# A three-stage perceiver layer: transposes moved from TensorE to the DMA queue, and the loop order laid out anew

### What does this kernel compute?

```python
x = x + xattn(layernorm(x), ctx, Wq, Wkv, Wo, bo)      # 16 heads of 64; softmax over the 256 rows of ctx
x = x + attn(layernorm(x), Wq2, Wk2, Wv2, gamma, beta) # 16 heads of 16; scores times |i-j|/s; layernorm of the output
x = x + ffn(layernorm(x), w1, conv_w, conv_b, w2)      # both layers with 8-bit rows and ternary weights,
                                                       # between them a depthwise convolution of 3 taps and silu
```

### Which lines change?

All transposes on TensorE but those of the silu output (F4) are replaced by transposing DMA transfers from SBUF to SBUF, issued on SyncE's queue. Such a transfer moves two-byte elements, so the split into halves now comes before it: for the probabilities ScalarE writes the high half (PH), GpSimd the low half (PL), and one transfer turns both (DT, 128 x 1024 elements). The same is done with the normalised rows of the three stages (nH, nL, nD), the probabilities of the self attention (AH, AL, AD, 128 x 2048) and the quantized hidden rows (F5, 128 x 1024). Buffers of the chain become deeper: four of E, two of prob, four of pT. The product with the reciprocal on GpSimd becomes two instructions with a scalar for each row. The quantization of the feed-forward weights moves to two places in pass 1. ORDER is a new order of the events.

```diff
+NE, NP, NT = 4, 2, 4
 ORDER = [
-    ("qp", 1, 1), ("qp", 1, 2),
-    ("S", 1), ("PV", 0), ("qp", 1, 3), ("CX", 3), ("T", 0), ("EX", 1), ("RC", 1),
-    ("S", 2), ("F1",), ("q", 2), ("EX", 2), ("out", 3), ("q", 3), ("RB",), ("PV", 1), ("X0",), ("RC", 2),
...
+    ("PV", -1), ("S", 1), ("qp", 1, 1), ("F1",), ("qp", 1, 2), ("CX", 3), ("qp", 1, 3), ("LX", 0), ("out", 3),
+    ("EX", 1), ("RC", 1), ("q", 2), ("PH", 0), ("PL", 0), ("F1a",), ("PH", 1), ("DT", 0), ("RB",), ("S", 2),
+    ("EX", 2), ("F1b",), ("PL", 1), ("nH", "F"), ("y", 0), ("y", 1), ("nL", "F"), ("A1",), ("S", 3), ("q", 3),
+    ("EX", 3), ("qp", 2, 0), ("LX", 1), ("RC", 2), ("DT", 1), ("nD", "F"), ("RC", 3), ("qp", 2, 1), ("qp", 2, 2),
+    ("qp", 2, 3), ("S", 4), ("S", 5), ("A1a",), ("PH", 2), ("PV", 0), ("PH", 3), ("nH", "A"), ("PL", 2), ("PL", 3),
...
+QUANTIZE = {
+    ("F4", 1, 1): [("WS", 3), ("WT", 3), ("WU", 3), ("LW", 4), ("W", 4)],
+    ("F6",): [("WS", 4), ("WT", 4), ("WU", 4)],
+}
...
         @block.sync
+                    elif k == "DT":
+                        sp.wait_ge(p_low, 16 * i + (e[1] + 1))
+                        sp.sem_inc(sp_passed, 1)
+                        if it.key != 0 or e[1] >= NT:
+                            sp.wait_ge(full, it.pv_full(e[1] - NT))
+                            sp.sem_inc(sp_passed, 1)
+                        sp.dma_start_transpose(pT[:, e[1] % NT].rearrange("p h t (j q) -> p (h t j) q", j=2),
+                                               prob[:, e[1] % NP].rearrange("p h t j k -> p (h t j k)")).then_inc(pT_in[e[1] % NT], 16)
...
         @block.gpsimd
             def scale(idx, slot):
                 pool.wait_ge(rden_done, idx + 1)
-                pool.tensor_tensor(E[:, slot], E[:, slot], rden[:, slot, :].unsqueeze(2).broadcast_to([P, 2, NK]),
-                                   ALU.mult).then_inc(scaled, 1)
+                pool.sem_inc(pool_passed, 1)
+                for j in range(2):
+                    last = pool.tensor_scalar(E[:, slot, :, j, :], E[:, slot, :, j, :], rden[:, slot, j:j + 1], 1.0, ALU.mult, ALU.mult)
+                last.then_inc(scaled, 1)
...
+                    elif k == "PL":
+                        pool.wait_ge(p_high, 16 * i + (e[1] + 1))
+                        flat = lambda t: t.rearrange("p t j k -> p (t j k)")
+                        pool.tensor_tensor(flat(prob[:, e[1] % NP, 1]), flat(E[:, e[1] % NE]), flat(prob[:, e[1] % NP, 0]),
+                                           ALU.subtract).then_inc(p_low, 1)
...
         @block.scalar
-                    elif k == "T":
-                        act.activation(pT_hi[:, e[1] % 2], two(bank[:]), ACT.Copy).then_inc(hi_ready, 1)
+                    elif k == "PH":
+                        act.wait_ge(scaled, 16 * i + (e[1] + 1))
+                        if it.key > 0 or e[1] >= NP:
+                            act.wait_ge(*pT_landed(i, e[1] - NP))
+                        flat = lambda t: t.rearrange("p t j k -> p (t j k)")
+                        act.activation(flat(prob[:, e[1] % NP, 0]), flat(E[:, e[1] % NE]), ACT.Copy).then_inc(p_high, 1)
...
         @block.vector
-                    elif k == "T":
-                        low(pT_lo[:, e[1] % 2], two(bank[:]), pT_hi[:, e[1] % 2]).then_inc(moved_d, 1)
...
         @block.tensor
-                    elif k == "T":
-                        s = e[1]
-                        pe.wait_ge(scaled, 16 * i + (s + 1))
-                        for kt in range(2):
-                            for j in range(2):
-                                last = pe.transpose(bank[:, kt * 256 + j * P:kt * 256 + (j + 1) * P], E[:, s % 2, j, kt * P:(kt + 1) * P], ident[:])
                     elif k == "PV":
...
+                        pe.wait_ge(*pT_landed(i, e[1]))
```

More of the change, by code:

```diff
@@ L123, in present @@
     k = e[0]
[L124 to L129, removed]
+    if k in STEP:
+        return 0 <= i + e[1] // STEPS < NG
     if k in ("qp", "q"):
         return cross and (e[1] < 4 or nxt)
+    if k in ("nH", "nL", "nD"):
+        return {"X": nxt, "A": prev, "F": ffn}[e[1]]
     if k in ("lnT", "X0", "X1", "X1a", "LX"):
@@ L148, in events @@
             out.append(e)
-            if e[0] == "T":
+            if e[0] == "DT":
                 out += WEIGHTS.get((i, e[1]), [])
+        elif i == 1:
+            out += QUANTIZE.get(e, [])
     return out
@@ L188, in n_moved_a, with _after, after_in @@
 def n_moved_a(e):
-    return {"EX": 1, "F4b": 2, "F5": 1}.get(e[0], 0)
+    return {"EX": 1, "F4b": 2}.get(e[0], 0)
+def _after(l, e):
+    return sum(n_full(x) for x in l[l.index(e) + 1:])
+AFTER_F6 = {2: _after(LISTS[2], ("F6",)), NG - 1: _after(LISTS[2], ("F6",)),
+            NG: _after(LISTS[NG - 1], ("F6",)), NG + 1: _after(LISTS[NG], ("F6",))}
+def after_in(key, e):
+    l = LISTS[{2: 2, NG - 1: 2, NG: NG - 1, NG + 1: NG}[key]]
+    return sum(n_full(x) for x in l[l.index(e) + 1:])
+AFTER_F3 = {k: after_in(k, ("F3", 3)) for k in (2, NG - 1, NG, NG + 1)}
 class Iteration:
@@ L224, in thru, with pv_full @@
         return self.before(f, sum(f(x) for x in self.events[:n + 1]))
+    def pv_full(self, k):
+        if ("PV", k) in self.events:
+            return self.thru(n_full, ("PV", k))
+        return self.thru_last(n_full, ("PV", k + STEPS))
     def bank(self, e):
@@ L252, in bank_free @@
         f = n_moved_a if freed_by_act(own) else n_moved_d
-        return f, it.thru(f, release_event(own))
+        return [(f, it.thru(f, release_event(own)))]
     if it.key < 0:
-        return None
+        return []
     found = {}
@@ L262, in bank_free @@
             found.setdefault(f, []).append(sum(f(y) for y in l[l.index(release_event(x)) + 1:]))
[L263 to L266, removed]
+    return [(f, it.before(f, -min(after))) for f, after in found.items()]
 def program(nc, x, ctx_n, ctx_t, wq, wkT, wv, wo, bo, w2q, w2k, w2v, gamma, beta, w1T, w2T, cw, cb, dist, out):
@@ L299, in program @@
         xh = an = xn = on = rows
-        xT_hi, xT_lo = sb("xT_hi", [P, KD, GT], F16), sb("xT_lo", [P, KD, GT], F16)
+        halves = sb("halves", [P, 2, 2, D], F16)
+        turned = {c: sb(f"turned{c}", [P, 2, 2, KD, P], F16) for c in "XAF"}
         qs = sb("qs", [P, 2, QH, GT], F16)
         qp_hi, qp_lo = sb("qp_hi", [P, 2, KD, GB, QH, S], F16), sb("qp_lo", [P, 2, KD, GB, QH, S], F16)
-        E = sb("E", [P, 2, 2, NK], F32)
-        nmax, den, rden = sb("nmax", [P, 2, 2], F32), sb("den", [P, 2, 2], F32), sb("rden", [P, 2, 2], F32)
-        pT_hi, pT_lo = sb("pT_hi", [P, 2, 2, QH * S], F16), sb("pT_lo", [P, 2, 2, QH * S], F16)
+        E = sb("E", [P, NE, 2, 2, P], F32)
+        nmax, den, rden = sb("nmax", [P, NE, 2], F32), sb("den", [P, NE, 2], F32), sb("rden", [P, NE, 2], F32)
+        prob = sb("prob", [P, NP, 2, 2, 2, P], F16)
+        pT = sb("pT", [P, NT, 2, 2, QH * S], F16)
         o_hi, o_lo = sb("o_hi", [P, 2, KD * QH, GT], F16), sb("o_lo", [P, 2, KD * QH, GT], F16)
@@ L358, in program @@
         x_in, xn_done, xres_in, xres_b = sem("x_in"), sem("xn_done"), sem("xres_in"), sem("xres_biased")
-        max_done, exp_done, rden_done, scaled = sem("max_done"), sem("exp_done"), sem("rden_done"), sem("scaled")
+        max_done, rden_done, scaled = sem("max_done"), sem("rden_done"), sem("scaled")
+        p_high, p_low, pT_in = sem("p_high"), sem("p_low"), [sem(f"pT_in{n}") for n in range(NT)]
+        sp_passed, pool_passed = sem("sp_passed"), sem("pool_passed")
         st_ready = {c: sem(f"stats_ready{c}") for c in "XAOF"}
@@ L362, in program @@
         steps_of = {c: sem(f"steps{c}") for c in "XAOF"}
+        rows_hi, rows_lo, rows_in = ({c: sem(f"{n}{c}") for c in "XAF"} for n in ("rows_hi", "rows_lo", "rows_turned"))
         padded, an_done, x1_beta = sem("padded"), sem("an_done"), sem("x1_beta")
@@ L374, in program, with pT_landed, nth, rows_read @@
         two = lambda t: t.rearrange("p (k t) -> p k t", k=2)
+        def pT_landed(i, k):
+            return pT_in[k % NT], 16 * (STEPS // NT) * i + 16 * (k // NT + 1)
+        def nth(it, c):
+            return {"X": it.i + 1 if it.key >= 0 else 0, "A": it.i - 1, "F": it.i - 2}[c]
+        def rows_read(it, c):
+            before = {"F": (), "A": (("F", -1), ("X", 1)), "X": (("A", 0), ("X", 1)), "O": (("X", 2), ("A", 0))}[c]
+            return next((rows_lo[p], it.i + n) for p, n in before
+                        if p == "X" and c != "O" or ("nL", p) in it.events)
+        def halves_read(it, c):
+            p = {"F": "X", "A": "F", "X": "A"}[c]
+            if c == "F" and it.key >= NG:
+                p = "A"
+            elif ("nD", p) not in it.events and c != "F":
+                p = "X"
+            return rows_in[p], 16 * {"F": it.i + (1 if p == "X" else -1), "A": it.i - 1 if p == "F" else it.i + 1,
+                                     "X": it.i if p == "A" else it.i + 1}[c]
         def iterations(eng, body):
@@ L411, in _, with next_blocks @@
                 sp.dma_start(dst[:], src).then_inc(small_in, 16)
```

(153 more changed lines are left out.)

85 lines of the change are left out of this document (41 added, 44 removed), and 52 rows, old and new, of tables (LAST, ORDER, WEIGHTS).

### What does the profiler show before the change?

How to read it: one execution, slowest core, us unless ns; L and a number is a source line. 1 busy time by engine, 2 the same in 40 slices (tenths; PEclk the granted TensorE clock), 3 DMA queues, 4 the chain that set the end, 5 groups by cost and what they waited for, 6 DMA issues and landing times.

```text
span 1620.9 us, 45468 instructions
## 1 busy us (share of the span) xinstructions
PE 1523.8 (94%) x16068; PEld 1318.5 (81%) x16068; DVE 1374.7 (85%) x2719; ACT 1195.2 (74%) x2684; POOL 703.5 (43%) x1134
## 2 busy tenths in 40 slices
PE   3889999999999999999999999999999999999843
PEld 2768788888988888888888888898888889888632
DVE  5768989898998989899898989889898989989564
ACT  4666677878777787878777787877778787877433
POOL 3224372734436272543636263453627354353320
PEclk9999999999999999999999999999999999999876
DMA  6221010101101010110102020110101011000000
GB/s 153 73 72 60 21 54 21 60 21 34 35 15 58 21 60 21 41 40 15 47 21 60 21 60 21 34 31 17 60 21 60 21 34 46 15 28 9 14 14 7
DMA packets 59696, 61.40 MB, mean 38 GB/s; under 512 B 5648, under 2 KB 56976, under 8 KB 59536
## 3 DMA queue, kind: packets, MB, share of 16 engines
q1 hardware_dynamic: 59536, 58.92, 12.5%
HBM read 50.51 MB, written 4.19 MB: 34 GB/s over the span
## 4 chain that ended last, share of the span: by engine, by line
PE 89%; DVE 5%; ACT 4%; POOL 2%; issue 1%; SPq 0%; DMA 0%; DVEq 0%; POOLq 0%; ACTq 0%
PE bank L911 53%; PE bank L981 7%; PE bank L956 7%; PE bank L1007 5%; PE bank L1079 3%; PE bank L1051 3%; PE bank L1097 2%; PE bank L1059 2%; PE bank L1086 2%; PE bank L1069 1%; PE bank L1040 1%; PE bank L1024 1%; PE bank L1092 1%; ACT E L617 1%; PE bank L934 0%
## 5 line engine op out<-in xcount | busy, mean ns | idle before, releaser
L503 POOL TENSOR_TENSOR E<-E,rden 128x512 f32<-128x512 f32 x256 | 265.8, 1041 | 560.5 <-DVE rden L717 560.3
L911 PE MATMUL bank<-pT_hi,c_hi 128*128 128x256 f16 x1024 | 279.7, 273 | 9.9 <-ACT E L617 8.2
L911 PE MATMUL bank<-c_hi,qp_hi 128*128 128x256 f16 x1024 | 281.2, 275 | 3.4 <-DVE qp_lo L696 3.2
L911 PE MATMUL bank<-c_lo,qp_hi 128*128 128x256 f16 x1024 | 281.2, 275 | 0.0
L911 PE MATMUL bank<-c_hi,qp_lo 128*128 128x256 f16 x1024 | 281.1, 275 | 0.0
L911 PE MATMUL bank<-pT_hi,c_lo 128*128 128x256 f16 x1024 | 279.4, 273 | 0.0
L911 PE MATMUL bank<-pT_lo,c_hi 128*128 128x256 f16 x1024 | 279.3, 273 | 0.0
L593 ACT ACTIVATE o_hi<-bank 128x512 f16<-128x512 f32 x256 | 153.4, 600 | 143.2 <-PE bank L911 141.1
L617 ACT ACTIVATE E<-bank,nmax 128x256 f32<-128x256 f32 x512 | 238.7, 481 | 15.7 <-DVE nmax L712 15.4
L590 ACT ACTIVATE pT_hi<-bank 128x512 f16<-128x512 f32 x256 | 152.9, 597 | 105.4 <-PE bank L981 105.3
L696 DVE TENSOR_TENSOR o_lo<-bank,o_hi 128x512 f16<-128x512 f32 x256 | 174.7, 687 | 36.5 <-ACT o_hi L593 33.5
(11 more groups left out here) (183 smaller groups left out, 4127.5 us busy)
## 6 DMA issues: line engine op xcount, KB each, us to landing
cst<-in_ctx_n SPq DMA_DIRECT2D x64, 256.0 KB, 2.8
cst<-in_ctx_t SPq DMA_DIRECT2D x64, 256.0 KB, 3.6
xin<-in_x SPq DMA_DIRECT2D x16, 256.0 KB, 3.4
x<-in_x SPq DMA_DIRECT2D x16, 256.0 KB, 3.2
kd<-k SPq DMA_DIRECT2D x128, 32.0 KB, 2.0
out_dram<-yo SPq DMA_DIRECT2D x16, 256.0 KB, 3.0
sT<-in_wq SPq DMA_DIRECT2D x4, 256.0 KB, 8.3
o_hi<-in_wkT SPq DMA_DIRECT2D x4, 256.0 KB, 5.9
```

The lines of the kernel that those rows point to most:

```text
L503: pool.tensor_tensor(E[:, slot], E[:, slot], rden[:, slot, :].unsqueeze(2).broadcast_to([P, 2, NK]), ALU.mult).then_inc(scaled, 1)
L911: last = pe.matmul(o, a, b, start=(k == 0), stop=(k == n - 1))
```

### How long did it take before?

| | |
|---|---|
| median of three runs | 1619.7 us (1619.23 to 1621.31) |
| the profiled execution's own time | 1622.69 us |
| its span | 1620.9 us |
| TensorE busy | 1523.8 us (94%) |
| VectorE busy | 1374.7 us (85%) |
| ScalarE busy | 1195.2 us (74%) |
| GpSimd busy | 703.5 us (43%) |
| the 16 DMA engines, busy share | 12.5% on the data queue |

### What did the forecast say?

TensorE was taken to bound the kernel, busy for all 93.0 us of a steady pass. 1620 - 178 us of transposes = 1442, + 19 us of waits + 9 us for the ends = 1470 us, 8 times in 10 between 1438 and 1590.

### Faster or slower?

Faster: a run takes 6.7% less time than it did.

The kernel takes 1509.97 us after the change (median of four runs, 1509.59 to 1515.11), before it 1619.47 us in the same comparison: a ratio of 0.9332, 95% interval 0.9308 to 0.9355. It is faster by 109.5 us. The forecast was 1470 us with a range from 1438 to 1590.

A forecast was written before the change was run, and what follows sets the result against it.

The forecast's parts named there:

- The pass, forecast 9.9 us shorter: Steady loop pass of 93.0 us: 11.1 us of transposes leave TensorE, 1.2 us of waits are added.
- 11.1 us for the transposes: Five sets of transposes leave TensorE: about 11% of the chain, 178 us of the span, 11.1 us a pass.
- 1.2 us of waits: Added to each pass for one more GpSimd-ScalarE hand-over and a transfer per softmax tile; 19 us over 16 passes.
- Other engines would still fit: In a pass, VectorE at 67.5 us, GpSimd 68 and ScalarE about 72 all fit in TensorE's 81.9 us.
- half of the 2.13 us for 1024: GpSimd's gained subtractions, mostly of 512 columns, priced from 2.13 us for 1024 columns: about 24.5 us a pass.
- The queue as the new limit, at 4 us per 256 KB in series: Transposing transfers occupy the one queue: pass 100 us, kernel 1732 us; strongest way to slower, slower given 0.19.
- 16 full passes and 9 us for the ends: Whole kernel: 178 us saved and 19 us of waits over 16 passes, plus 9 us for unhidden transfer latency at the ends.

### Why was the prediction right, and where the missing 40 us are?

**What made the kernel faster.** TensorE was the limit of the loop, with 93.0 us busy in a pass of 93.0 us, and the change takes 108 transposes a pass off it: 64 of the probabilities of the cross attention, 16 of the self attention, 16 of the quantized rows and 12 of normalised rows. At the 0.109 us that the stream takes for one (36 matmuls in 3.93 us of the chain before) that is 11.8 us. The pass fell from 92.99 to 82.32 us, by 10.67 us, and twelve passes gave 128.1 us, more than the 113.0 us of the whole span. Two runs show that this is TensorE's time and not the new order's. With three of four transposes of the probabilities left out of the kernel before and nothing else changed, its pass fell by 5.24 us to 87.75 us, and 48 x 0.109 is 5.2. With 64 matmuls whose results are overwritten put into a pass of the kernel after the change, its pass rose by 5.7 us to 88.02 us and the kernel to 1596.6 us. The other 44 transposes at 0.109 us would bring that pass to 92.8 us, an estimate, next to 92.99 us before: by it the new order and the deeper buffers alone are worth about nothing in a pass. Whether the old order could also have gone below 87.75 us isn't shown.

**The pass, forecast 9.9 us shorter, was 10.7 us shorter: right.** The forecast took 11.1 us for the transposes, from shares of the chain rounded to whole per cent, and added 1.2 us of waits. Counted out it is 11.8 us less 1.1 us; and of the 7.0 us of added matmuls 1.3 us went into gaps of the pass.

**Other engines would still fit: right, but for VectorE with a wrong size.** In a pass GpSimd is busy for 69.5 us (68 forecast), ScalarE for 70.9 (72) and VectorE for 74.6 (67.5). Of the 7 us that VectorE is over, about 6 are instructions that got longer beside a busier GpSimd; the last section tells of them. GpSimd's subtraction of 512 columns took 1.19 us, where the forecast had half of the 2.13 us for 1024. Neither cost the loop time by these rows, since TensorE was busy for 81.5 of the 82.3 us.

**The queue as the new limit, at 4 us per 256 KB in series: didn't come.** This was the forecast's way to a slower kernel, a pass of 100 us. The transfer of a probability tile lands 3.2 us after its issue and holds SyncE for 1.24 us. A transfer of twice the size lands after 4.4 us, so the further 256 KB cost about 1.2 us. A pass issues 21 of the first kind and 2 of the second, about 30 us of SyncE's time, and the DMA engines are busy for 56% of the pass.

**The step that failed: 16 full passes and 9 us for the ends.** The forecast credited all 16 groups with the 9.9 us of a steady pass and charged 9 us for the ends. The loop stores one group's result in each pass, and only the twelve passes between its first and last store are known to have saved so much. The rest of the span was to lose 4 x 9.9 - 9 = 30.6 us and grew by 15.1 us. The difference, 46 us, is more than the 40 us by which the time was missed, as the loop gave 9 us more than forecast (128.1 us for 12 x 9.9). TensorE's busy time did fall at the ends as well, but the span didn't follow it. To the first store (before, after) and from the last store of the loop to the end (before, after):

```profile
core 0: us, PE busy (x) PEld busy (x) DVE busy (x) ACT busy (x) POOL busy (x), PEclk, DMA share, GB/s
0.00:305.40 305.40, 263.94 (x2581) 223.10 (x2582) 241.78 (x421) 206.61 (x466) 122.17 (x175) 0.97 0.23 62
0.00:313.30 313.30, 235.57 (x2318) 196.69 (x2319) 214.33 (x356) 203.33 (x457) 187.92 (x279) 0.92 0.55 114
1421.30:1620.90 199.60, 143.97 (x1442) 117.86 (x1439) 134.91 (x283) 104.39 (x214) 59.78 (x120) 0.84 0.05 15
1301.10:1507.90 206.80, 125.21 (x1272) 101.64 (x1270) 120.72 (x256) 98.04 (x208) 92.84 (x161) 0.79 0.31 60
```

TensorE is busy for 28.4 and 18.8 us less, and the two stretches are 7.9 and 7.2 us longer. What the traces and runs show of it:

- The start. The first transposition was a part of TensorE's stream. It became a transfer behind 24 loads on the same queue and landed after 7.67 us, and the first projection started at 26.1 us in the place of 15.8. With that transfer issued ahead of 15 of the loads, the first store came 7.2 us earlier, and the kernel took 1503.7 us in the place of 1510.0.
- Pass 1. The change also gathers the quantization of the feed-forward weights in two lumps, and TensorE waited 12.0 and 5.9 us for VectorE there. With the steps spread out again as before the change, the first store came 7.8 us earlier and the kernel took 1503.0 us. The rest of the two waits came back as a wait of 6.6 us for a transposing transfer behind a load of weights. A part of what the lumps cost may be TensorE's clock: in the wait of 12.0 us, which began at 199 us, the granted clock fell from 1.00 to 0.50 of full (from 2.4 to 1.2 GHz), and it was still 0.50 from 210 to 215 us, when the matmuls ran again. How much of the 7.8 us that is, no run separates.

```profile
205.00:210.00 5.00, 0.00 (x0) 0.00 (x0) 2.60 (x2) 0.00 (x0) 0.00 (x0) 0.50 0.86 217
210.00:215.00 5.00, 3.87 (x60) 3.18 (x61) 4.80 (x10) 1.75 (x3) 3.61 (x6) 0.50 0.24 46
```

- The early passes weren't full of TensorE's work before the change either: in the 85 us of pass 0 it was busy for 70.5 us, in the 90 us of pass 1 for 85.1 us. So what leaves its stream there need not come back as time.
- The last pass, where each step waits for the one before. Its rows are turned there by four transposes, an eviction and a subtraction before the change, and by a split and a transfer after it. From the end of the quantization of the rows (a multiplication on VectorE, line 800 before, 923 after) to the first feed-forward product it is 2.7 us before and 5.3 us after, in the timelines of before and of after:

```profile
1585.67 0.62 DVE L800 TENSOR_SCALAR rows<-rows,inv 128x256 f32<-128x256 f32 x2
...
1586.43 1.09 PE L1024 MATMUL bank<-ident,rows 128*128 128x128 f32 x4 [15.63 <-DVE rows L800]
1587.55 0.60 ACT L611 ACTIVATE xqT_hi<-bank 128x512 f16<-128x512 f32 x1 [3.69 <-PE bank L1024]
1588.18 0.69 DVE L696 TENSOR_TENSOR xqT_lo<-bank,xqT_hi 128x512 f16<-128x512 f32 x1 [1.90 <-ACT xqT_hi L611]
...
1589.02 0.37 PE L1079 MATMUL bank<-xqT_hi,t 128*128 128x256 f16 x1 [1.50 <-DVE xqT_lo L696]
```
```profile
1468.53 0.61 DVE L923 TENSOR_SCALAR rows<-rows,inv 128x256 f32<-128x256 f32 x2
1469.18 0.63 ACT L701 ACTIVATE halves<-rows 128x512 f16<-128x512 f32 x1 [2.46 <-DVE rows L923]
1469.88 1.15 POOL L628 TENSOR_TENSOR halves<-rows,halves 128x512 f16<-128x512 f32 x1 [4.29 <-ACT halves L701]
1471.20 1.24 SPq L536 DMA_TRANSPOSE turnedF<-halves  x1
...
1474.41 1.86 PE L1169 MATMUL bank<-turnedF,t 128*128 128x256 f16 x8 [20.75 <-DMA turnedF<-halves]
```

The two runs, with the first transfer ahead of the loads and with the quantization spread out, account for 15 of the 46 us, if they add up, which wasn't tried. The cause of the other 31 us stays open in part: the shares of the early passes, of the end and of the lower granted clock at both ends (0.92 for 0.97, 0.79 for 0.84) are read from the traces and weren't separated by a run.

### What carries over to other kernels?

In this loop, where one engine was busy for the whole pass, work taken off it came back at its price in the stream, 0.109 us a matmul less about 1 us of new gaps, while the others kept some us of slack. That slack has to be checked first: the 83.2 us of VectorE's work in the old pass are more than the new pass has, so by these rows its subtractions had to move too, which no run tried by itself. Credit such a gain only to passes in which that engine really was full, and price the fill and the drain by themselves: a hand-over that is hidden in the loop (here split, transfer and landing, 5.3 us where it was 2.7) is paid in full there. A short transfer that an engine waits for, on a queue that also carries bulk loads, is better issued ahead of them: 3.19 us to landing in the place of 7.67.

### What did the runs show of the hardware that was not expected?

Some of VectorE's instructions took up to four times as long beside a busier GpSimd, with the same shapes. One line, min/median/max in ns, before and after:

```profile
L797 DVE TENSOR_SCALAR rows<-rows,sc x32: 346/351/354, 230.5 to 1585.3; 128x256 f32<-128x256 f32 x32
```
```profile
L920 DVE TENSOR_SCALAR rows<-rows,sc x32: 346/1354/1390, 245.9 to 1468.1; 128x256 f32<-128x256 f32 x32
```

In a steady pass after the change the same holds of the sum and product for silu (683 ns before, 1179 after) and of the rounding of the hidden rows (712 before, 1375 after), in all about 6 us a pass (2.8 for lines 920 and 923, 2.0 for the silu, 1.3 for the rounding):

```profile
L944 DVE SCALAR_TENSOR_TENSOR sT<-sT,cv 128x512 f32<-128x512 f32 x4 | 4.6, 1179 | 0.0
L967 DVE TENSOR_SCALAR nb<-nf 128x1024 bf16<-128x1024 f32 x2 | 2.8, 1375 | 0.7 <-ACT nf L786 0.7
```

The instructions that read a PSUM bank kept their times (o_lo 687 and 682 ns, the row maxima 680 and 681 ns). In the last pass, where no instruction of GpSimd runs between 1478 and 1500 us, the rounding took 0.68 us and a silu instruction 0.69 us, as before the change. So a busier GpSimd is the likely cause; no run took its work out of the loop to show it. The Trainium skill, page SBUF — State Buffer, section "Who interferes with whom", says that VectorE shares one pair of SBUF ports with GpSimd, and that its instructions with two SBUF inputs (beside an instruction of GpSimd that reads SBUF), and those such as `tensor_scalar` that can enter a mode with two ports, can be held up until the instruction of GpSimd has ended; those that read at most one tensor from SBUF outside such a mode are not. The rows agree with that in which instructions grew, with the numbers above.

Also not expected: issuing a transposing transfer of 256 KB holds SyncE for 1.24 us (median), a plain load of 256 KB for about 0.4 us. Behind the loads of the start the issue alone took 4.80 us. Behind bulk loads the transfer landed after 7.67 us (the loads of the start) and 6.45 us (1 MB of weights), in the place of about 3.1 us.
